# Expert slots that begin at batch 0's best expert, with the last cross batch closed and the experts chosen inside slot 0; steps of self attention reordered

### What does this kernel compute?

```python
x = _layernorm(x + _L0_attn_ref(x, ...))              # x inside is itself normed, rope, causal mask
x = _layernorm(x + _L0_xattn_ref(x, ctx_1024, ctx_1024, Wq, Wk, Wv, Wo))
# the experts
pooled = x.mean(axis=1)                               # one row per batch
logits = pooled @ Wr
top_scores, top_idx = jax.lax.top_k(logits, 2)
weights = jax.nn.softmax(top_scores, axis=-1)
h = gelu(einsum('btd,bkdf->bktf', x, W1[top_idx]) + b1[top_idx])   # 512 -> 2048
y = einsum('bktf,bkfd->bktd', h, W2[top_idx]) + b2[top_idx]        # 2048 -> 512
x = _layernorm(x + einsum('bk,bktd->btd', weights, y))
```

### What was edited?

The kept tiles of a new class `Begun` outlive the cross stage. In the last cross batch, SyncE loads the router's weights and `b1`, batch 0's best expert is chosen alone (`e0`), and the first two chunks of its weights and batch 0's rows are loaded and split. The slots are sorted from that expert on, round the eight. The blocks of the router and of `b1` are gone: the last batch's closing, the choice of all experts and the tables of slots run on the engines between the steps of slot 0, whose order is written out (`OPEN_PE`, ...). In self attention a few steps of the last group change places, and in its setup `brep` moves from VectorE to ScalarE and the columns of gamma and beta are loaded ahead of the first weight.

```diff
 PE1 = ...
-       + [("S", 3), ("nturn", 0), ("nturn", 1), ("V", 2), ("R", 2), ("nturn", 2), ("nturn", 3), ("nval", 0)] + turns_of(3))
+       + [("S", 3), ("nturn", 0), ("nturn", 1), ("nturn", 2), ("V", 2), ("R", 2), ("nturn", 3), ("nval", 0)] + turns_of(3))
 DVE1 = ...
-        + parts_of(3, 0) + [("nturn", 0), ("nturn", 1), ("V", 2), ("R", 2)] + parts_of(3, 2) + [("nturn", 2), ("nturn", 3), ("nval", 0)]
+        + parts_of(3, 0) + [("nturn", 0), ("nturn", 1), ("nturn", 2)] + parts_of(3, 2) + [("V", 2), ("R", 2), ("nturn", 3), ("nval", 0)]
 ACT1 = ...
-        + [("spread", 2), ("nturn", 0), ("nturn", 1)] + parts_of(3, 0) + [("V", 2)] + parts_of(3, 1) + [("nturn", 2), ("nturn", 3)] + parts_of(3, 2)
-        + [("ohi", 2)] + parts_of(3, 3) + turns_of(3) + [("spread", 3)])
+        + [("spread", 2), ("nturn", 0), ("nturn", 1), ("nturn", 2)] + parts_of(3, 0) + [("V", 2)] + parts_of(3, 1) + [("nturn", 3)] + parts_of(3, 2, 3)
+        + [("ohi", 2)] + turns_of(3) + [("spread", 3)])
...
             sp.dma_start(xs[:, :, :], x[0].rearrange("(t p) d -> p t d", p=P)).then_inc(s["xs_in"], 16)
-            load_weight(0)
             with nc.allow_non_contiguous_dma("gamma and beta as columns, once"):
...
+            load_weight(0)
             load_weight(1)
...
-LAST_PE2 = last_of(PE2, ("lxt", 0), ("lxt", 1))
-LAST_ACT2 = last_of(ACT2, ("lxt", 0), ("lxt", 1))
-LAST_DVE2 = last_of(DVE2, ("end", 0), ("lnorm", 0), ("lxt", 0), ("lxt", 1))
+FIRST_EXPERT, B1_TURN = ("e0", 0), ("b1", 0)
+LAST_PE2 = behind(behind(last_of(PE2), ("v", 1), FIRST_EXPERT), ("V", PAIRS - 2), B1_TURN)
+LAST_ACT2 = behind(last_of(ACT2), ("outhi", PAIRS - 2), ("xhi", 0), ("chi", 0), ("chi", 1))
+LAST_DVE2 = [("e0col", 0)] + behind(behind(last_of(DVE2), ("v", 1), FIRST_EXPERT), ("V", PAIRS - 2), B1_TURN, ("xlo", 0), ("clo", 0))
...
-            store(B - 1)
-            store_transposed(B, 2 * B + 2)
-            sp.wait_ge(s["r_dve"], Ring2(B - 1).freed(("lxt", 1)))
-            sp.dma_start(pooled_out, pooled[:, :, :]).then_inc(s["pooled_done"], 16)
-            sp.wait_ge(s["pooled_done"], 16)
+            last = Ring2(B - 1)
+            sp.wait_ge(s["e0_ready"], 1)
+            e0 = sp.value_load(begun.etab[0:1, 0:1], min_val=0, max_val=E - 1)
+            sp.wait_ge(s["r_ready"], last.use(("v", 3)))
+            sp.dma_start(begun.b1rows[:, :], ffn[2].rearrange("e (t p) -> (e t) p", p=P)).then_inc(s["b1_in"], 16)
+            for c in range(2):
+                sp.dma_start(begun.raw[c][:, :, :], ffn[1][e0].rearrange("(k p) f -> p k f", p=P)[:, :, c * 512:(c + 1) * 512]).then_inc(s["chunk_in"], 16)
+            sp.wait_ge(s["r_ready"], last.use(("prj", PAIRS - 1)))
+            sp.dma_start(begun.xraw[:, :, :], x2T[1]).then_inc(s["x_in"], 16)
...
-FIRST3 = [("nx", 0)] + [("nsplit", c) for c in CHUNKS[:2]] + [("nh", 0)] + [("nsplit", c) for c in CHUNKS[2:-1]]
+OPEN_PE = [("h", 0), ("h", 1), ("y", 0), ("keys", 0), ("h", 2), ("table", 0), ("y", 1), ("h", 3), ("y", 2), ("nh", 0), ("y", 3)]
+OPEN_ACT = [("h", 0), ("split", ("w2", 0)), ("xt", 0), ("xt", 1), ("split", ("w1", 2)), ("h", 1), ("second", 0), ("split", ("w2", 1)),
+            ("split", ("w1", 3)), ("h", 2), ("split", ("w2", 2)), ("split", LATE)]
+OPEN_DVE = [("close", 0), ("split", ("w1", 1)), ("norm", 0), ("h", 0), ("split", ("w2", 0)), ("xt", 0), ("xt", 1), ("split", ("w1", 2)),
+            ("logits", 0), ("h", 1), ("keys", 0), ("split", ("w2", 1)), ("table", 0), ("split", ("w1", 3)), ("h", 2), ("split", ("w2", 2)),
+            ("split", LATE)]
...
-        route(nc, pooled_in, wr, H_ps, table, etab, btab, newtab)
...
+            for kind, i in OPEN_PE:
+                if kind == "h":
+                    hidden(0, i, turn_last if i == 1 else None)
+                elif kind == "nh":
+                    hidden(1, 0)
+                elif kind == "y":
+                    result(0, i, logits_of if i == 0 else None)
```

More of the change, by code:

```diff
@@ L800, in last_of, with behind @@
     return [st for st in order if st[0] not in ("nx", "nprj", "nv", "nS")] + list(more)
-LAST_PE2 = last_of(PE2, ("lxt", 0), ("lxt", 1))
-LAST_ACT2 = last_of(ACT2, ("lxt", 0), ("lxt", 1))
-LAST_DVE2 = last_of(DVE2, ("end", 0), ("lnorm", 0), ("lxt", 0), ("lxt", 1))
+def behind(order, step, *more):
+    return [st for each in order for st in ([each] + list(more) if each == step else [each])]
+FIRST_EXPERT, B1_TURN = ("e0", 0), ("b1", 0)
+LAST_PE2 = behind(behind(last_of(PE2), ("v", 1), FIRST_EXPERT), ("V", PAIRS - 2), B1_TURN)
+LAST_ACT2 = behind(last_of(ACT2), ("outhi", PAIRS - 2), ("xhi", 0), ("chi", 0), ("chi", 1))
+LAST_DVE2 = [("e0col", 0)] + behind(behind(last_of(DVE2), ("v", 1), FIRST_EXPERT), ("V", PAIRS - 2), B1_TURN, ("xlo", 0), ("clo", 0))
 RBANKS2 = 4
-SLOTS2 = {"T": 1, "prj": 1, "nprj": 1, "V": 1, "v": 1, "nv": 1, "nx": 1, "xt": 2, "lxt": 1}
+SLOTS2 = {"T": 1, "prj": 1, "nprj": 1, "V": 1, "v": 1, "nv": 1, "nx": 1, "xt": 2, "e0": 1, "b1": 1}
 def slots(order):
@@ L1096, in _, with own_step @@
             dve.wait_ge(s["made"], 2)
+            def own_step(own, last):
+                last.then_inc(s["own_dve"], 1)
+                stand(dve, s["own_dve"], own.next(), s["stood"])
             def body(b, order, own):
@@ L1254, in body @@
                         last.then_inc(s["r_ready"], 1)
-                    elif kind in ("xt", "lxt"):
-                        pe.wait_ge(s["out_ready"], b + (kind == "lxt") + 1)
+                    elif kind == "e0":
+                        pe.wait_ge(s["e0col_ready"], 1)
+                        pe.wait_ge(s["rows_in"], 16)
+                        for k in range(KT):
+                            last = pe.matmul(ps[0:B, 0:E], begun.e0col[:, k, :], begun.wr[:, k, :], start=k == 0, stop=k == KT - 1)
+                        last.then_inc(s["r_ready"], 1)
+                    elif kind == "b1":
+                        pe.wait_ge(s["b1_in"], 16)
+                        pe.transpose(ps[:, 0:P], begun.b1rows[:, :], ident[:, :]).then_inc(s["r_ready"], 1)
+                    elif kind == "xt":
+                        pe.wait_ge(s["out_ready"], b + 1)
                         for a in range(2):
@@ L1401, in experts @@
-def experts(nc, x2, x2T, pooled_in, wr, w1, b1, w2, b2, out):
+            return ctx.enter_context(nc.sbuf_tensor("g_" + name, shape, dt))
+        self.pooled, self.acc = sb("pooled", [P, KT, B + 1]), sb("acc", [P, T, D])
+        self.wr, self.logits, self.e0, self.etab = sb("wr", [P, KT, E]), sb("logits", [B, E]), sb("e0", [B, 1]), sb("etab", [1, 1], I32)
+        with ExitStack() as early:
+            self.b1rows, self.e0col, self.top, self.index = [early.enter_context(nc.sbuf_tensor("g_" + name, shape, dt)) for name, shape, dt in (
+                ("b1rows", [P, P], F32), ("e0col", [P, KT, B], F32), ("top", [B, 8], F32), ("index", [B, 8], mybir.dt.uint32))]
@@ new lines, in __init__ @@
+        self.early = [("w1h0", [KT, 512], F32R), ("xraw", [KT, L], F32), ("xh", [KT, L], F32R), ("xl", [KT, L], F32R), ("hf0", [2, L], F32),
+                      ("b1T", [4, P], F32), ("w1l", [KT, 512], F32R), ("w1h1", [KT, 512], F32R), ("raw0", [KT, 512], F32), ("raw1", [KT, 512], F32)]
+        with ExitStack() as early:
+            tiles = [early.enter_context(nc.sbuf_tensor("g_" + name, [P] + shape, dt)) for name, shape, dt in self.early]
+        w1h0, self.xraw, self.xh, self.xl, self.hf0, b1T, self.w1l, w1h1, raw0, raw1 = tiles
@@ L1406, in experts, with room @@
+        self.b1T = b1T[:, 0, :].rearrange("p (e t) -> p e t", e=E)
+        self.w1h, self.raw = [w1h0, w1h1], [raw0, raw1]
+    def room(self):
+        return sum(a * b for _, (a, b), _ in self.early)
+def experts(nc, x2, x2T, w1, w2, b2, out, ident, begun):
     with ExitStack() as ctx:
@@ new lines, in experts @@
+        index = sb("index", [B, 8], mybir.dt.uint32)
+        gap, second, total = sb("gap", [B, 1]), sb("second", [B, 1]), sb("total", [B, 1])
+        iota_k, iota_s, iota_b = sb("iota_k", [B, 2], I32), sb("iota_s", [B, SLOTS], I32), sb("iota_b", [B, 1], I32)
+        pair_no, slot_no = sb("pair_no", [B, 2]), sb("slot_no", [B, SLOTS])
+        value = sb("value", [B, 2, 3])
+        ahead, wrapped, key = sb("ahead", [B, 2]), sb("wrapped", [B, 2]), sb("key", [B, 2])
+        small_ident, ones = sb("small_ident", [B, B]), sb("ones", [B, B])
@@ new lines, in experts @@
+        spread = sb("spread", [B, B, 2])
+        less = sb("less", [B, 2, SLOTS])
+        rank = sb("rank", [B, 2])
+        chosen = sb("chosen", [B, 2, SLOTS])
+        raw = begun.raw + [sb(f"raw{i}", [P, 4, 512]) for i in range(2, RING)]
+        wh = {"w1": begun.w1h + [sb(f"w1h{c}", [P, KT, 512], F32R) for c in range(2, FC)], "w2": [sb(f"w2h{c}", [P, FT, D], F32R) for c in range(FC - 1)]}
+        assert LATE == ("w2", FC - 1)
+        with nc.sbuf_tensor("e_wide", [B, 2, 3, P], F32) as wide:
+            pass
@@ L1487, in slot_of @@
         def slot_of(eng, n, late, rest):
-            if isinstance(n, int) and n == 0:
```

(196 more changed lines are left out.)

280 lines of the change are left out of this document (103 added, 177 removed).

### What did one profiled run look like?

How to read it: one execution, slowest core, us unless ns; L and a number is a source line. 1 busy time by engine, 2 the same in 40 slices (tenths; PEclk the granted TensorE clock), 3 DMA queues, 4 the chain that set the end, 5 groups by cost and what they waited for, 6 DMA issues and landing times. The chain is left out here.

```text
span 3444.5 us, 71212 instructions
## 1 busy us (share of the span) xinstructions
PE 3312.3 (96%) x23223; PEld 2958.1 (86%) x23223; DVE 1807.9 (52%) x4504; ACT 1757.6 (51%) x4504; POOL 1254.4 (36%) x1745
## 2 busy tenths in 40 slices
PE   7999999979999999999999599999999999999997
PEld 5888888868999889999899589899998889898987
DVE  6888888857666656666566432422223442424332
ACT  4777777757666665666566332422233442324331
POOL 5666666633444444444444201211111112122121
PEclk9999999989999999999999799999999999999999
DMA  2101111131011010111000311311132441414310
GB/s 88 35 33 34 33 37 37 37 120 64 32 37 43 31 42 30 37 43 43 30 34 22 113 71 63 138 55 55 52 112 83 151 147 55 151 49 152 133 69 36
DMA packets 97811, 225.87 MB, mean 66 GB/s; under 512 B 7776, under 2 KB 8032, under 8 KB 97760
## 3 DMA queue, kind: packets, MB, share of 16 engines
q1 hardware_dynamic: 83936, 174.89, 14.4%
q0 software_dynamic: 13824, 50.34, 4.1%
HBM read 165.40 MB, written 59.80 MB: 65 GB/s over the span
## 5 line engine op out<-in xcount | busy, mean ns | idle before, releaser
L1601 ACT ACTIVATE e_hf<-e_H,e_b1cur 128x256 f32<-128x256 f32 x512 | 214.5, 471 | 904.9 <-PE e_H L50 904.4
L48 PE MATMUL e_H<-e_xh,e_w1h 128*128 128x256 f32 x2048 | 581.1, 284 | 26.2 <-DVE e_w1l L1658 13.3
L1664 DVE TENSOR_TENSOR e_hl<-e_hf,e_hh 128x512 fp32r<-128x512 f32 x256 | 165.8, 689 | 835.8 <-ACT e_hh L1607 835.8
L50 PE MATMUL e_H<-e_xh,e_w1l 128*128 128x256 f32 x2048 | 580.8, 284 | 0.0
L49 PE MATMUL e_H<-e_xl,e_w1h 128*128 128x256 f32 x2048 | 580.8, 284 | 0.0
L48 PEld LDWEIGHTS e_H<-e_xh,e_w1h 128*128 128x128 f32 x2048 | 394.1, 192 | 34.1 <-issue 15.9
L48 PE MATMUL e_Y<-e_w2h,e_hh 128*128 128x512 f32 x1024 | 401.2, 392 | 4.1 <-DVE e_hl L1664 3.6
L49 PE MATMUL e_Y<-e_w2l,e_hh 128*128 128x512 f32 x1024 | 400.9, 391 | 0.0
L50 PE MATMUL e_Y<-e_w2h,e_hl 128*128 128x512 f32 x1024 | 399.2, 390 | 0.0
L49 PEld LDWEIGHTS e_H<-e_xl,e_w1h 128*128 128x128 f32 x2048 | 394.1, 192 | 4.6
L50 PEld LDWEIGHTS e_H<-e_xh,e_w1l 128*128 128x128 f32 x2048 | 394.0, 192 | 0.0
(11 more groups left out here) (212 smaller groups left out, 8453.2 us busy)
## 6 DMA issues: line engine op xcount, KB each, us to landing
e_raw<-in_L_ffn_W_dram SPq DMA_DIRECT2D x64, 1024.0 KB, 7.3
e_xraw<-x2T SPq DMA_DIRECT2D x32, 512.0 KB, 3.3
e_acc<-x POOLq DMA_DIRECT2D x32, 512.0 KB, 4.2
x<-e_acc POOLq DMA_DIRECT2D x32, 512.0 KB, 3.1
out_dram<-e_res POOLq DMA_DIRECT2D x32, 512.0 KB, 3.2
a_xs<-in_x_dram SPq DMA_DIRECT2D x17, 512.0 KB, 3.4
x<-c_acc SPq DMA_DIRECT2D x17, 512.0 KB, 2.8
x2T<-c_outT SPq DMA_DIRECT2D x17, 512.0 KB, 2.9
```

The lines of the kernel that those rows point to most:

```text
L48: pe.matmul(out, sh, mh, start=first, stop=False)
L50: return pe.matmul(out, sl, mh, start=False, stop=last)
L1601: last = act.activation(hf[j][:, a, :], H_ps[2 * (c % 2) + j][:, a * L:(a + 1) * L], ACT.Gelu, bias=b1cur[:, FT * c + 2 * j + a:FT * c + 2 ...
L1664: dve.tensor_tensor(hl[c % 2][:, 2 * j:2 * j + 2, :], hf[j][:, :, :], fp(hh[c % 2][:, 2 * j:2 * j + 2, :]), ALU.subtract).then_inc(s["h_lo ...
```

### What were the times without the change?

| what | us |
|---|---|
| median of 3 runs | 3448.74 (3446.8 to 3449.35) |
| the profiled execution's own time | 3446.21 |
| its span in the trace | 3444.5 |
| PE busy | 3312.3 (96% of the span) |
| DVE, ACT, POOL busy | 1807.9, 1757.6, 1254.4 |

### What was predicted before the run?

TensorE was taken to bound the kernel nearly everywhere, so only its idle or low-clock time could be won. Passage 25, self attention 9 and setup 2 sum to 36 us: 3412 us predicted, between 3394 and 3428.

### Faster or slower?

The kernel now needs 1.7% less time.

| what | before | changed |
|---|---|---|
| median, us | 3447.77 (4 runs) | 3390.12 (3388.09 to 3390.6, 4 runs) |
| ratio to before | | 0.9831 (95% interval 0.9816 to 0.9845) |
| span of the profiled execution, us | 3444.5 | 3389.0 |
| PE busy, us | 3312.3 | 3301.7 |

The page after, PE and its granted clock in 40 slices: the low slice at the passage to the experts is gone.

A forecast was written before the change was run, and what follows sets the result against it.

The forecast's parts named there:

- the passage from cross attention to the experts: From 1913 to 1995 us, 38.2 us idle: 18 stay, about 20 are won, with the clock's 5 in all 25.
- its term for the clock: At the passage to the experts, some 5 us more won since fewer products run at half clock.
- The crossing between two blocks: At the passage to the experts, 8.3 us idle stay, taken from the row for self to cross attention.
- The 4 us for steps of slot 0 that wait for the choice: In slot 0, steps wait for the choice on VectorE: an estimated 4 us of idle time that stays.
- The last cross pair: Some 3 us lost as ScalarE copies two chunks and VectorE splits one ahead of the last pair's turns.
- The reordered self attention: In self attention, one turn moved ahead avoids 13.6 us of bank waits over 15 batches; 9 us counted as won.
- The setup: At the start, which opens with a 9.7 us wait for the first rows, earlier columns may give 2 us.
- The feared way to a slower kernel: Preloads delay the last cross pair, the choice stalls slot 0, self order costs 0.5 us a batch: near 3457; slower, chance 0.03.

The follow-up runs named there:

- the four kernels whose hidden products take 117 ns and second products 227: Changed kernel, 3390.12 us; with choice ahead of slot 0's products, 3401.84; with late chunk and row loads, 3393.1; kernel before, pads of 32 and 2016 bytes around slot's rows, 3434.99.
- the two with 117 and 233: Kernel before with 32 bytes left empty ahead of the slot's rows and 32 or 96 bytes behind them: 3440.79 and 3442.67 us.

### Why was the prediction too small?

The direction and the place were right: the main cause is the passage from cross attention to the experts. TensorE stood for 37.0 us between the last output product of the cross stage and slot 0's first product, and stands for 0.5 now; with the last batch's closing and slot 0 counted in, the passage gained 39 of the 55.5 us between the traces, where 25 were forecast. The sum fell short at three steps, and by 3 us at its term for the clock.

- **The crossing between two blocks (parts of the program that the engines leave together), forecast as 8.3 us that stay, costs 0.5.** The row it was taken from, TensorE's wait between self and cross attention, was read as the price of a crossing. It is a chain of that place: VectorE and GpSimd close the last batch for 4.9 us, its store takes 3 more, and only then the next block begins. The changed passage has no closing or store ahead of the crossing. This is the largest error, 7.8 us.
- **The 4 us for steps of slot 0 that wait for the choice were not there.** TensorE is busy for all 60 us from 1923 on, behind the crossing. The choice is long enough to matter: put ahead of slot 0's products it keeps TensorE from them for 16.9 us and the kernel takes 3401.8 us instead of 3390.1. But it is cut into steps between product chunks of about 5.5 us each, and none of them came too late.
- **An effect that was in no term: 6.3 us in slots whose steps did not change.** The forecast held that only time in which TensorE stands still or runs at a low clock can be won; here the products themselves became faster. The kept tiles moved other tiles, and in two of a slot's four chunks, and partly in a third, weights and rows no longer lie alike modulo 256 bytes; a product of 256 columns there starts after 117 instead of 120 ns, and a slot takes 44.47 instead of 44.88 us. With 32 bytes of padding that put them alike again, the kernel took 3395.95 us instead of 3390.12, and the stretch from slot 2 to the end 1371.9 us, as before (1371.8), instead of 1365.5.

The other terms came out near their size. The last cross pair was forecast to lose 3 us to the early copies and splits and lost 3.1. Started only at the last pair's end, these loads and splits leave a 10.2 us wait ahead of slot 0: the passage took 6.8 us longer in that trace, but the execution was 3.4 us ahead when it reached the passage, and the kernel took 3393.1 us, 3 more. The reordered self attention was to give 9 us and gave 7.9: the 13.6 us of waits for a PSUM bank went, and part came back in the next group of turns, 1.88 instead of 1.40 us in a batch. The setup was to give 2 and gave 2.2; its opening wait grew from 9.7 to 10.3 us, but the 1.0 us wait for the copied columns went, and the wait ahead of the first scores fell from 5.7 to 4.0 us.

The clock was to give 5 us and gave more. The passage gained 39.3 us, 31.3 of them idle time (38.2 to 7.0 us), so 8 are busy time. Before, 19.7 us of TensorE's busy time there lay in stretches with a granted clock of 0.50; now it is 4.8 us. A product of 256 columns takes 0.21 us from start to start in such a stretch and 0.12 at the full clock, so by estimate 6.6 of the 8 us are the clock's. Another 1.0 us is the places of the operands: with the 32 bytes of padding the passage took that much longer.

The feared way to a slower kernel, a choice that stalls slot 0 at a low clock, did not occur: behind slot 0's first product the trace shows no wait of TensorE in that slot.

### What carries over to other kernels?

A wait at the border of two stages is taken apart before it is used as the price of a border: look at what the other engines do in it, and count only what the new border will have too. A serial choice can go beside the first products of the work that it chooses for, if the first choice alone is known early; here that hid a chain of 16.9 us. And where tiles are added, compare the spacing of products in stages that were not touched: 32 bytes of padding alone moved this kernel by 5.8 us.

### What did the runs show of the hardware?

- In the expert slots the pace of dense fp32r products depends on where their two SBUF operands lie. With stationary and moving operand alike modulo 256 bytes, 256 columns took 119.8 ns and 512 columns 227.9; apart, 116.7 and 232.6 to 233.0. So 256 columns gain 3 ns from an offset and 512 columns lose 5. With the first kind apart and the second alike, the kernel before took 3435.0 us instead of 3445.8, by padding alone. Self attention's projections in the kernel before fit in: 512 columns, 32 bytes apart, 232 to 235 ns. The cross stage's output products do not: 512 columns, alike before and 224 bytes apart after, took 232 ns in both. (All offsets are worked out from the order and the sizes of the tiles.) So the place alone does not set the pace. Why it is so is open, and the modulus of 256 was not tested by itself.
- The Trainium skill, "TensorE: Matmul & The Clock Gate" (section "Wait — 56ns, not 53.3ns?"), gives a fixed cost of about 2.5 ns per product over the columns at 2.4 GHz, in a part whose example is bf16. As an estimate by that, 256 columns would take 109.2 ns and 512 215.8. The fp32r products of the slots took at best 116.7 and 227.7 where the slot's pace was read, and their surplus varies with the addresses.
- Slots that take new weights make TensorE wait 1.9 us. In the kernel before and in the changed one with the 32 bytes of padding, the granted clock fell to 1.2 GHz behind one of those seven waits; in the four kernels whose hidden products take 117 ns and second products 227, behind three to five, at 1.5 us each; in the two with 117 and 233, behind none and one. Each is one execution, and why it falls is open.
